# Fewer counts in setup, and another order with ScalarE roots in layer 3's attention loop

### What is the reference?

```python
def _ln(x, g, b):
    xc = x - x.mean(-1, keepdims=True)
    return xc * jax.lax.rsqrt(jnp.square(xc).mean(-1, keepdims=True) + EPS) * g + b
...
ms = src_s[edge_src] + dst_s[edge_dst]
mv = src_v[edge_src] + dst_v[edge_dst]
h = jax.nn.silu(_ln(edge_scalars @ rw1 + rb1, rg1, rbe1))
h = jax.nn.silu(_ln(h @ rw2 + rb2, rg2, rbe2))
w = h @ rw3 + roff
...
a = jnp.einsum('ehk,hk->eh', _smooth_leaky(alpha), alpha_dot)
amax = jax.lax.stop_gradient(jax.ops.segment_max(a, edge_dst, num_segments=n))
a = jnp.exp(a - amax[edge_dst])
a = a / (jax.ops.segment_sum(a, edge_dst, num_segments=n)[edge_dst] + 1e-12)
ns = jax.ops.segment_sum(vs * a[..., None], edge_dst, num_segments=n).reshape(n, H * H0)
```

### Which lines change?

Three parts. Setup makes one-hots only of each edge tile's last destination, in one pass over all 1,568 tile ends; node phase 0 then fetches, for each node tile, the edge tile in which each node's run ends, counts there, and derives `e.last` and `e.carry` at its end. In layer 3's loop the stages of TensorE, ScalarE and VectorE stand in another order. The inverse deviations of layer 3 come from ScalarE's Sqrt and VectorE's reciprocal with one Newton step in place of GpSimd's power.

```diff
 setup, vector and tensor engine
-            def hots(r, b, n):
...
-            rounds(dve, [(hots, 0)], S)
-            dve.wait_ge(counted, S)
+            tt(is_lo[:, :, :], iota[0:TP, :].unsqueeze(1).to_broadcast([TP, TQ, P]),
+               lo[:, :].unsqueeze(2).to_broadcast([TP, TQ, P]), ALU.is_equal).then_inc(hot, 1)
+            tt(is_hi[:, :, :], iota[0:TP, 0:NT].unsqueeze(1).to_broadcast([TP, TQ, NT]),
+               hi[:, :].unsqueeze(2).to_broadcast([TP, TQ, NT]), ALU.is_equal).then_inc(hot, 1)
+            dve.wait_ge(loaded, 9 * 16)
...
+            dve.wait_ge(counted, 1)
...
-            rounds(pe, [(count, 1)], S)
+            pe.wait_ge(hot, 2)
+            for q in range(TQ):
+                mm = nc.tensor.matmul(counts[:, 0:NT], is_lo[:, q], is_hi[:, q], start=q == 0, stop=q == TQ - 1)

 layer 3's loop, GpSimd
-            stages = [(fetch, LP - 2), (add_rows, LP - 1)] if L1 else [(fetch, LP - 2), (power, 0)]
+            stages = [(fetch, LP - 2), (add_rows, LP - 1)] if L1 else [(fetch, LP - 2)]
 TensorE
-                   [(weights, LW), (ex, LE), (turn, LT), (maps_al, LT), (zt, 1), (maps_at, LT),
-                    (z, 0), (maps_sv, LT), (sums, LJ)], S, extra=((zt, z), 2) if not L1 else ((), 0))
+                   [(weights, LW), (ex, LE), (turn, LT), (maps_al, LT), (zt, 1), (z, 0),
+                    (maps_at, LT), (maps_sv, LT), (sums, LJ)], S, extra=((zt, z), 2) if not L1 else ((), 0))
 ScalarE
+            def roots(q, b, n):
+                k0, k1 = layers(q)
+                wait(act, VZ, q, "ve")
+                if not early(q, 1):
+                    wait(act, VR, q - 1, "rec")
+                act.nop(nofuse=True)
+                af(rt[:, k0:k1, :], ve[:, k0:k1, :], ACT.Sqrt).then_inc(AR.sem, 1)
...
-                   [(exps, LE), (wrap, LP), (spread, LJ), (turn, LT), (bends, LT), (silu, 1), (squares, 0),
-                    (joint, LJ), (same_dst, LJ - 1)], S, extra=((silu, squares), 2) if not L1 else ((), 0))
+                   [(exps, LE), (spread, LJ), (turn, LT), (bends, LT), (silu, 1), (squares, 0),
+                    (same_dst, LJ - 1), (wrap, LP - 1), (joint, LJ), (roots, 0)], S, extra=((silu, squares, roots), 2) if not L1 else ((), 0))
 VectorE
             def scaled(q, b, n):
...
-                wait(dve, KN, q, "rs")
+                wait(dve, AR, q, "rt")
...
+                done(nc.vector.reciprocal(f, rt[:, k0:k1, :]))
+                wait(dve, VR, q, "rec")
+                done(tt(fsq[:, k0:k1, :], f, f, ALU.mult))
+                wait(dve, VR, q, "sq")
+                done(stt(out=fsq[:, k0:k1, :], in0=v, scalar=-0.5, in1=fsq[:, k0:k1, :], op0=ALU.mult, op1=ALU.mult))
+                wait(dve, VR, q, "half")
+                done(stt(out=f, in0=fsq[:, k0:k1, :], scalar=1.5, in1=f, op0=ALU.add, op1=ALU.mult))
...
-                   [(scaled, 1), (product_a, LP), (joint, LJ), (bends, LT), (product_b, LP),
-                    (hidden, 1), (variance, 0), (add_rows, LP - 1), (shifts, LT)], S,
+                   [(add_rows, LP - 1), (product_a, LP), (product_b, LP), (scaled, 1), (joint, LJ), (bends, LT),
+                    (hidden, 1), (variance, 0), (shifts, LT)], S,

 node phase 0, GpSimd and VectorE, once per node tile
+            def fetch_tile(r):
...
+                pool.indirect_dma_start(trow[:, p, :], None, d["dst_rows"].rearrange("a (t f) -> (a t) f", f=P),
+                                        bass.IndirectOffsetOnAxis(ap=e.carry[:, r:r + 1], axis=0)).then_inc(rows_in[p], 16)
...
+                if layer == 0 and i + 1 < NT:
+                    fetch_tile(i + 1)
...
+            def count_upto(r, p, k):
...
+                done(tt(upto[:, b, :], trow[:, p, :], node_id[:, bass.ds(r, 1)].to_broadcast([P, P]), ALU.is_le))
+                wait(dve, NC_, r, "upto")
+                dve.nop(nofuse=True)
+                done(nc.vector.tensor_reduce(both[:, 1, bass.ds(r, 1)], upto[:, b, :], AX.X, ALU.add))
...
-                   ([(stats, lag_x)] if opens else []), NT, RB)
+                   ([(stats, lag_x)] if opens else []) + ([(count_upto, 3)] if layer == 0 else []), NT, RB)
```

More of the change, by code:

```diff
@@ L168, in setup @@
         RW = EP // P
+        TP, TQ = 112, T // 112
         iota = tmp("iota", [P, P])
[L170 to L174, removed]
+        tile_end = tmp("tile_end", [TP, TQ], I32)
+        hi_i = tmp("hi_i", [TP, TQ], I32)
+        hi = tmp("hi", [TP, TQ])
+        lo = tmp("lo", [TP, TQ])
+        is_lo = tmp("is_lo", [TP, TQ, P], BF16)
+        is_hi = tmp("is_hi", [TP, TQ, NT], BF16)
         ends = tmp("ends", [P, T + 1], I32)
@@ L177, in setup @@
         pen = tmp("pen", [P, RW])
+        pad = tmp("pad_resets", [1, P])
         tri = tmp("tri", [P, P])
@@ L181, in setup @@
         offs = tmp("offs", [P, NT + 1])
[L182 to L188, removed]
+        tile_of = tmp("tile_of", [P, NT])
         zrow = tmp("zrow", [P, 3 * P])
@@ L192, in setup @@
         sums = loc.enter_context(nc.psum_tensor("sums", [P, 512], F32))
-        loaded, stored = sem("loaded"), sem("stored")
+        loaded, ends_in, stored = sem("loaded"), sem("tile_ends_loaded"), sem("stored")
         consts, ready, crowed = sem("consts"), sem("ready"), sem("carry_row_zeroed")
@@ L200, in _ @@
         def _(sp):
+            sp.dma_start(tile_end[:, :], d["dst_cols"][P - 1:P, :].rearrange("a (p f) -> (a p) f", p=TP)).then_inc(ends_in, 16)
             load_blocks(sp, loaded, [
@@ L221, in _ @@
                     n += 1
-            sp.wait_ge(ready, 3)
-            sp.dma_start(e.pens[EP:EP + P].rearrange("(a f) -> a f", a=1), tri[0:1, :]).then_inc(stored, 16)
+            sp.dma_start(e.pens[EP:EP + P].rearrange("(a f) -> a f", a=1), pad[:, :]).then_inc(stored, 16)
             sp.wait_ge(stored, 16 * n)
@@ L241, in _ @@
         def _(dve):
-            dve.wait_ge(loaded, 9 * 16)
+            tt, ts = nc.vector.tensor_tensor, nc.vector.tensor_scalar
             dve.wait_ge(consts, 6)
-            nc.vector.tensor_scalar(hi_i[:, :], e.dst[:, :], 7, None, ALU.logical_shift_right).then_inc(vec, 1)
+            dve.wait_ge(ends_in, 16)
+            ts(hi_i[:, :], tile_end[:, :], 7, None, ALU.logical_shift_right).then_inc(vec, 1)
             dve.wait_ge(vec, 1)
@@ L247, in _ @@
             dve.wait_ge(vec, 2)
-            nc.vector.scalar_tensor_tensor(out=lo[:, :], in0=hi[:, :], scalar=-float(P), in1=e.dst[:, :],
+            nc.vector.scalar_tensor_tensor(out=lo[:, :], in0=hi[:, :], scalar=-float(P), in1=tile_end[:, :],
                                            op0=ALU.mult, op1=ALU.add).then_inc(vec, 1)
-            nc.vector.tensor_tensor(e.chain[:, :], ends[:, 1:T + 1], ends[:, 0:T], ALU.is_equal).then_inc(vec, 1)
-            nc.vector.tensor_tensor(pen[:, :], run[:, 1:RW + 1], run[:, 0:RW], ALU.is_equal).then_inc(vec, 1)
+            dve.wait_ge(vec, 3)
@@ new lines, in _ @@
+            tt(is_lo[:, :, :], iota[0:TP, :].unsqueeze(1).to_broadcast([TP, TQ, P]),
[3 more added lines that the diff above has]
+            dve.wait_ge(loaded, 9 * 16)
+            tt(e.chain[:, :], ends[:, 1:T + 1], ends[:, 0:T], ALU.is_equal).then_inc(vec, 1)
@@ L253, in _ @@
+            tt(pen[:, :], run[:, 1:RW + 1], run[:, 0:RW], ALU.is_equal).then_inc(vec, 1)
             dve.wait_ge(vec, 5)
-            nc.vector.tensor_scalar(pen[:, :], pen[:, :], 2 * BIG, -BIG, ALU.mult, ALU.add).then_inc(ready, 1)
+            ts(pen[:, :], pen[:, :], 2 * BIG, -BIG, ALU.mult, ALU.add).then_inc(ready, 1)
             nc.vector.memset(crow[:, 0:W + 8], 0.0).then_inc(crowed, 1)
             nc.vector.memset(crow[:, W + 8:W + 16], -BIG).then_inc(crowed, 1)
-            dve.wait_ge(crowed, 2)
+            nc.vector.memset(pad[:, :], -BIG).then_inc(crowed, 1)
@@ L258, in _ @@
+            dve.wait_ge(crowed, 3)
             nc.vector.memset(zrow[:, :], 0.0).then_inc(ready, 1)
-            def hots(r, b, n):
[L261 to L268, removed]
@@ L280, in _ @@
             dve.wait_ge(vec, 9)
-            nc.vector.tensor_tensor(end[:, :], sums[:, P:P + NT], offs[:, 0:NT], ALU.add).then_inc(vec, 1)
-            nc.vector.tensor_scalar(has[:, :], cnt[:, :], 0.0, None, ALU.is_gt).then_inc(vec, 1)
+            tt(tile_of[:, :], sums[:, P:P + NT], offs[:, 0:NT], ALU.add).then_inc(vec, 1)
+            dve.wait_ge(vec, 10)
+            ts(tile_of[:, :], tile_of[:, :], float(T - 1), None, ALU.min).then_inc(vec, 1)
             dve.wait_ge(vec, 11)
-            nc.vector.tensor_tensor(beg[:, :], end[:, :], cnt[:, :], ALU.subtract).then_inc(vec, 1)
@@ L286, in _ @@
[L286 to L308, removed]
+            nc.vector.tensor_copy(e.carry[:, :], tile_of[:, :]).then_inc(vec, 1)
@@ L310, in _ @@
         @block.tensor
         def _(pe):
[L312 to L319, removed]
@@ L321, in _ @@
-            rounds(pe, [(count, 1)], S)
+            pe.wait_ge(hot, 2)
+            for q in range(TQ):
```

(100 more changed lines are left out.)

### Where does the old version spend its time?

How to read it: one execution, slowest core, us unless ns; L and a number is a source line. 1 busy time by engine, 2 the same in 40 slices (tenths; PEclk the granted TensorE clock), 3 DMA queues, 4 the chain that set the end, 5 groups by cost and what they waited for, 6 DMA issues and landing times. The chain is left out here.

```text
span 18925.9 us, 407357 instructions
## 1 busy us (share of the span) xinstructions
PE 15308.6 (81%) x94843; PEld 12310.7 (65%) x94843; DVE 15149.4 (80%) x37017; ACT 10265.7 (54%) x26963; POOL 12776.9 (68%) x11958
## 2 busy tenths in 40 slices
PE   4899987899999999998655655768888888888867
PEld 2555555688888888887455555456766676667655
DVE  9688874799999999998677777477777777777767
ACT  0444444566776676665355555445555555555545
POOL 0577766777777777775577777556666667666645
PEclk9899998999999999999577777889999989999988
DMA  0599983433333333333378888333333333333323
GB/s 36 149 264 262 263 242 104 91 98 98 98 98 97 98 98 98 97 98 78 70 217 239 240 242 238 87 91 100 97 100 100 99 97 101 100 100 98 100 73 61
DMA packets 2142800, 2421.92 MB, mean 128 GB/s; under 512 B 311506, under 2 KB 1680567, under 8 KB 2142199
## 3 DMA queue, kind: packets, MB, share of 16 engines
q1 hardware_dynamic: 1622006, 1379.54, 23.7%
q0 software_dynamic: 520576, 1040.31, 23.1%
HBM read 1623.88 MB, written 794.75 MB: 128 GB/s over the span
## 5 line engine op out<-in xcount | busy, mean ns | idle before, releaser
L644 POOL DMA_INDIRECT edge_row<-table_src,setup_src_cols x3136 | 3424.8, 1092 | 955.5 <-issue 857.7
L1076 POOL DMA_INDIRECT edge_row<-table_src,setup_src_cols x3136 | 3175.1, 1012 | 1180.0 <-issue 868.1
L1076 POOL DMA_INDIRECT edge_row<-table_dst,setup_dst_cols x3136 | 3198.2, 1020 | 955.6 <-issue 955.0
L691 PE MATMUL edge_ps_a<-edge_msg,edge_same 128*128 128x384 f32 (+1 forms) x6272 | 1978.3, 445 | 1076.4 <-DVE edge_msg L814 758.0
L691 PEld LDWEIGHTS edge_ps_a<-edge_msg,edge_same 128*128 128x128 f32 x6272 | 1191.9, 222 | 1718.3 <-issue 1012.9
L720 ACT COPY edge_out<-edge_ps_a 128x384 f32<-128x384 f32 (+1 forms) x2352 | 1050.2, 462 | 930.9 <-PE edge_ps_a L691 924.9
L1091 POOL TENSOR_TENSOR edge_rs<-edge_ve,setup_minus_half 128x8 f32<-128x8 f32 (+1 forms) x394 | 897.5, 2278 | 956.9 <-DVE edge_ve L1495 956.6
L1366 ACT COPY edge_out<-edge_ring 128x328 f32<-128x328 f32 (+1 forms) x1568 | 677.7, 432 | 1518.8 <-PE edge_ring L1223 1444.3
L1234 PE MATMUL edge_ps_v<-edge_w_v,edge_x2t 128*128 128x64 f32 x6272 | 1318.4, 295 | 23.1 <-DVE edge_msg L1591 10.0
L1235 PE MATMUL edge_ps_v<-edge_w_v,edge_x3t 128*128 128x64 f32 x6272 | 1318.2, 295 | 0.0
L1223 PE MATMUL edge_ring<-edge_msg,edge_same 128*128 128x164 f32 (+1 forms) x6272 | 1279.5, 342 | 26.7 <-DVE edge_msg L1591 5.7
(11 more groups left out here) (402 smaller groups left out, 45922.8 us busy)
## 6 DMA issues: line engine op xcount, KB each, us to landing
edge_dst_b<-in_dst_rows SPq DMA_DIRECT2D x1568, 256.0 KB, 4.9
edge_rows<-edge_out SPq DMA_DIRECT2D x784, 384.0 KB
edge_rows<-edge_out SPq DMA_DIRECT2D x392, 352.0 KB
edge_rows<-edge_out SPq DMA_DIRECT2D x392, 336.0 KB, 4.2
edge_rows<-edge_out SPq DMA_DIRECT2D x392, 320.0 KB, 3.9
edge_row<-table_src,setup_src_cols POOLq DMA_INDIRECT x6272, 4.8
edge_feat<-in_ea_rows SPq DMA_DIRECT2D x392, 130.0 KB
edge_pen<-resets SPq DMA_DIRECT2D x3136, 16.1 KB
```

The lines of the kernel that those rows point to most:

```text
L644: pool.indirect_dma_start(row[:, p, g, :], None, e.tsrc[layer], bass.IndirectOffsetOnAxis(ap=e.src[:, t:t + 1], axis=0))\
L691: mm = nc.tensor.matmul(ps_a[:, bank, 0:MW], same[:, b, g], msg[:, b, g], start=True, stop=True)
L1076: pool.indirect_dma_start(row[:, b, k, g, :], None, table, bass.IndirectOffsetOnAxis(ap=cols[:, t:t + 1], axis=0))\
```

### What were the times without the change?

| | |
|---|---|
| time before, median of 3 | 18921.55 us (18896.64 to 18934.07) |
| the profiled execution | 18927.58 us, span 18925.9 us |
| TensorE matmul, busy share of the span | 15308.6 us, 81% |
| VectorE | 15149.4 us, 80% |
| GpSimd | 12776.9 us, 68% |
| ScalarE | 10265.7 us, 54% |
| granted TensorE clock, mean | 0.91 of full speed |
| layer 3's indirect loads on GpSimd (L1076) | 3136 from each table, 1012 and 1020 ns each |
| layer 3's power on GpSimd (L1091) | 394, 2278 ns each |
| node phase 0 in the stretch from 480 to 700 us | VectorE 109.5 us, ScalarE 124.3 us, GpSimd 82.2 us, TensorE 160.0 us busy |

### What was predicted before the run?

TensorE was taken to set layer 3's round of 14.9 us. The sum was 18921 - 424 (setup) + 45 (node phase 0) + 6 (chain) + 40 (layer 3's loop) = 18588 us; predicted 18590, between 18330 and 18830 us.

### Faster or slower?

New time over old: 1.1506, so slower.

The changed kernel takes 21765.77 us (median of 3, 21733.76 to 21797.16) against 18921.55 us. The ratio is 1.1506, 95% interval 1.1473 to 1.1538: 2844 us slower. The profiled execution spans 21795.4 us.

What follows compares the result with a forecast made beforehand.

Steps and rivals of the forecast that it cites:

- stays within the round: Layer 3's loop: VectorE gains about 0.9 us for reciprocal and Newton step, loses its wrap-copy wait, and does not lengthen the round.
- The slower side that the prediction named: Layer 3's loop: table loads not offset at all, 392 times 2.6 us or 1010 us, giving 19560 us; slower had chance 0.07.
- Setup was to save 424 us: Setup: VectorE's 392 rounds of one-hots for every edge tile go; counting tile ends is mostly hidden behind input loads.
- node phase 0 and the chain behind it: Node phase 0: 98 more indirect loads and 98 pairs of VectorE instructions, mostly hidden, add 45 us; the short chain 6 us.
- TensorE's wait for VectorE's bend: Layer 3's loop: with z ahead of maps_at, eight or more matmuls cover this 1.02 us wait, minus 1.0 us a round.
- Two table loads a round: Layer 3's loop, ScalarE: Sqrt and the Tanh after it each load a table, 1.28 us each.
- the wait for the exponentials: Layer 3's loop, TensorE: square root and table loads, 2.8 us, replace same_dst's 1.9 us; with issue time plus 1.1 us.
- the two waits of TensorE: Layer 3's round: waits of 1.07 us for the exponentials and 1.02 us for VectorE's bend, changing by plus 1.1 and minus 1.0.
- The 800 us that the loop was to gain without table loads: Layer 3's loop: without table loads in the rounds it would gain some 800 us more, thought unlikely.

### Why was the prediction wrong?

**The main cause: a wait on a buffer that the new VectorE order moved ahead of work for the same round.** In layer 3's loop VectorE's stage product_b writes the products x1 and x23, of which there is one copy, and so waits until TensorE has transposed the previous block out of them. In VectorE's old list product_b stood behind scaled, joint and bends, and the transposes were long done: it never waited. In the new list it stands ahead of them, and the transposes come in the same round, behind the exponentials. VectorE then stood still for 9.4 us of a round of 23.1 us. The stage scaled, now behind product_b, wrote its rows zn late, and TensorE, which transposes them, waited 3.3 us for them. With a second copy of x1 and x23, and nothing else altered, the kernel took 18414.53 us instead of 21765.77 us, 0.974 of the kernel before. The new orders and the square root all stood in that run, so none of them makes the loss without this wait. A stage is thus delayed not only by the order of its own engine's list, but also by every wait for another engine that stands in the stages ahead of it.

**The step that failed** was the sentence that VectorE "stays within the round". It added up VectorE's work (0.9 us for reciprocal and Newton step more, the wait for ScalarE's wrap copy less) and did not go through the waits of each stage that changed its place. With the second copy of x1 and x23 VectorE was busy for 12.1 us of a round of 14.49 us, so its work did fit, and only the wait did not. That wait is written in product_b, `wait(dve, PX, r - 1, "x3")`, and with the lags given (product_b at 4 rounds, the transposes at 5) its block r - 1 is transposed in the very round in which VectorE gets to block r. The slower side that the prediction named, 19560 us with both table loads unpaid, was the wrong mechanism too: with GpSimd's power in place of the square root, so without these loads, and with the wait left in, the kernel still took 20456.47 us.

**The larger part of the growth came through the clock.** Of the 8.1 us by which a round grew, 2.9 us were pauses of TensorE and 5.2 us the same matmuls at a lower granted clock, 0.69 for 0.92 on average. In the round looked at the clock was 1.00 ahead of the pause for zn and 0.50 behind it, the lower of its two levels, 1.2 and 2.4 GHz; the eight matmuls of z behind the pause took 1.80 us where they took 1.10 us before. The prediction had no term for it. With the second copy of the tiles the clock was back at 0.94. The Trainium skill, page "TensorE: Matmul & The Clock Gate", section "HAM oscillation — how this bites in real kernels", describes a matmul kernel whose DMA waits throttle TensorE again at every step of its loop. The trace here agrees that waits in a loop can do so, here waits for another engine: four stretches of 23 us, one behind the other, had mean clocks of 0.72, 0.72, 0.65 and 0.72.

**What held.** Setup was to save 424 us and saved 427.6; node phase 0 and the chain behind it were to give back 51 us and gave back 47.5. TensorE's wait for VectorE's bend was to go and went, 1.02 to 0.0 us. Two table loads a round were expected and came, 1283 ns each. Under them the wait for the exponentials was to grow by 1.1 us: it grew by 0.8 us in the changed kernel, and by 1.2 us with the second copy of x1 and x23. There the round is 14.49 us, where the prediction came to about 15.0 us, and the time 18414.53 us, where it had 18590. So for the kernel without the missed wait the terms for the two waits of TensorE were close. The 0.5 us a round by which TensorE was busy for less time there (11.9 us at a clock of 0.94, for 12.4 us at 0.92) had no term. The 800 us that the loop was to gain without table loads was not worked out from any row; with the second copy in place, leaving out the root, its loads and the Newton step gained 747 us.

**The price of the square root.** With x1 and x23 held twice, going back from ScalarE's root to GpSimd's power took another 747 us off, to 17667.56 us in one run; with one copy of them it took off 1309 us. The 747 us are 1.9 us a round, of which 0.8 us is TensorE's shorter busy time at a clock of 0.99 for 0.94. On the chain the root adds two table loads of 1.28 us and 0.2 us of its own behind the joint copies, ahead of the exponentials that TensorE waits for. The Trainium skill, page "ScalarE: Activation LUTs", section "Table sets: the hidden batching unit", says that exp followed by sqrt takes two loads and advises to group calls by set; the trace agrees on two loads a round. The Trainium skill, page "ScalarE: Activation LUTs", section "What ACT_TABLE_LOAD costs", gives about 1283 ns for the load and 1380 ns of drain with it. Here the load is 1283 ns, it starts 0.02 us after the copy ahead of it ends, and the root starts 1.29 us after the load does, so no such drain shows.

**What stays open.** What sets the clock was not tried. A mean pause of 2.5 us ahead of zn's transposes went with a clock of 0.69 in the run with GpSimd's power back and one copy of x1 and x23, and one of 2.3 us for the exponentials with 0.94 in the run with two copies. With VectorE's old order alone the pause for the exponentials was 3.3 us and the clock 0.81: there the transposes of x, right behind the pause, were slow (418 ns each, 278 ns in the kernel before), and the products of the transposed x2, later in the round, fast again (275 ns). In the changed kernel these products took 421 ns. In the two runs with the wait on the transposes left in, the clock was 0.69; in the three without it, between 0.81 and 0.99.

### What carries over to other kernels?

When stages of a list change places, write down every wait of each moved stage, in which round the work it waits for now falls and behind what; the sum of busy times does not show a wait that closes a loop between two engines. A buffer with one copy can be safe in one order and a serial chain in another, and a second copy is a quick test. An inverse root by ScalarE in a loop that also uses exponentials cost two table loads a round here, so it belongs where nobody waits for ScalarE.

### What did the runs show of the hardware?

In the changed kernel TensorE's granted clock moved the time more than the pauses themselves. Per round, TensorE's busy time for the same matmuls was 11.1 us at a mean clock of 0.99, 11.9 at 0.94, 12.4 at 0.92, 13.6 at 0.81, and 16.9 and 17.6 at 0.69. It was not the sum of the pauses that set the clock: 2.9 us a round went with 0.69 (GpSimd's power back, wait left in), 2.6 us with 0.94 (x1 and x23 held twice) and 3.3 us with 0.81 (VectorE's old order).
